# One wait for half a ring of gathers, and a bound that leaves blank rows unread, in a graph and expert layer

## The chip, the cores and the metric

The program runs on one core of a Trainium2 chip. The metric is the time of one execution on the device, in microseconds (us). Three runs of the kernel before took 4110.11, 4114.44 and 4123.5 us; the median is 4114.44 us.

## The reference, cut to what matters

The input is 3125 nodes of 256 floats and 50000 edges (src, dst, type). The program makes a graph network of three message-passing layers and then a top-2 mixture of eight experts. All times discussed here lie in the graph layers. For each edge the query row of its src meets the key row of its dst, head against head (4 heads of 64), and the softmax over heads weighs the value row of the dst; the sums go to the src node:

```python
Q = (h @ Wq.T + bq).reshape(-1, H, DH)
K = (h @ Wk.T + bk).reshape(-1, H, DH)
V = (h @ Wv.T + bv).reshape(-1, H, DH)
scores = jnp.einsum('ehd,egd->ehg', Q[src], K[tgt]) / jnp.sqrt(jnp.float32(DH))
attn = jax.nn.softmax(scores, axis=-1)
msg = jnp.einsum('ehg,egd->ehd', attn, V[tgt]).reshape(-1, HID)
msg = msg + Ee[et]
proj = msg @ Wo.T + bo
return jax.ops.segment_sum(proj, src, num_segments=n_nodes)
```

## The kernel before, in words

**Sorting.** At the start the edges are placed by their src node into windows of 16 nodes. A window's edges fill tiles of 128 places; a tile belongs to one window. There are 588 tiles per layer (EB = 147 blocks of UB = 4 tiles), 75264 places for 50000 edges. Counted from the src array of the inputs, 492 tiles hold edges (the last tile of a window is often nearly full or nearly empty), and the last 96 tiles hold none. The places are filled by scattering codes into `rec_d`, which is first filled with `c_blank` (L363, L1704): a blank place gets a code below REAL, and its index, `rec[:, :, 0]` (L998), is an ordinary row number, spread over the nodes. A blank place has a zero row in `onehot`, so what it gathers is weighed with zero.

**A layer's edge phase** (`e_phase`, one function per engine) goes over the 588 tiles in turns of 24 tiles, that is 12 pairs (PAIRS) or 6 blocks of two pairs. It runs as a loop of turns on each engine, with the instructions of a turn written out in a fixed order, and semaphores between the engines.

- GpSimd (POOL) gathers the key and value rows of a tile, 128 rows of 2 KB from `kv_d` in HBM into one of 24 tiles of the ring `kv` (`half`, L549 to L561; the gather is L554). The indices of half a turn, 12 tiles, stand in `gidx`, copied from `rec` (L547). A pair of ring tiles may be gathered anew once the pair that lay there a turn ago has been aggregated (`agg_done`, wait at L552 for each pair). `hold` is a wait and an increment of a spare semaphore.
- TensorE (PE), per pair p: it transposes the keys of pair p + 1 (`keys`, L1426, after `gathered`), aggregates pair p - LAG, with LAG = 4 (`aggregate`, L1449, which releases the ring tiles through `agg_done`), adds the mask of pair p (L1432) and makes its scores (L1439, after ScalarE's copy of the keys).
- ScalarE (ACT), per pair: copies the transposed keys from PSUM (L1216), spreads the queries (L1211, L1212), and once per block takes the exponentials (L1221), in one order.
- VectorE (DVE), per block of two pairs: two maxima over the scores (L766), the softmax in small steps (L772 to L793), two products that spread the weights (L799), four sums into the windows' accumulators (L816). Once per turn it loads 24 window numbers into registers (L806).

The steps of pair p on PE, in the order of the turn:

```python
for p in range(pairs):
    if p + 1 < pairs:
        keys(p + 1, here[(p + 1) * 2 // PAIRS])
    elif not last:
        keys(0, ahead)
    if p >= LAG or not first:
        aggregate((p - LAG) % PAIRS, at[p], read[p])
    scores(i, p, at)
```

So the last pair of the first half, pair 5, is aggregated in step 9, and pair 0 of the next turn is transposed in step 11; pair 11 is aggregated in step 3 of the next turn, right behind the transposes of pair 4, and pair 6 is transposed in step 5.

**Between layers** (`uq_phase`) the nodes are updated and new keys and values are written to `kv_d`; the arena holds other tiles there. After the third layer come a final part (`uf_phase`), the routing, the experts and the combination. The change touches the start too: `sel_sy` is a constant of 48 partitions loaded last of the constants, and four memsets open VectorE's program (L643 to L646).

Of the kernel before, what the change touches and what calls it, by code (L numbers as in the profile page):

```python
# [22 lines left out]
P = 128  # L23
N, D, H, DH, E, L = 3125, 256, 4, 64, 50000, 3
NT = -(-N // P)
NP = NT * P
G = 5
NG = NT // G
W = 16
NW = NP // W  # L30
# [6 lines left out]
KS = CH - MP  # L37
SY = 3 * W
REAL = 65536
UB = 4  # L40
TURN = 6
EB = -(-(E + -(-N // W) * (P - 1)) // (P * UB))
EP = 2 * EB
ET = -(-EB * UB // 8) * 8
# [3 lines left out]
PAIRS = TILES // 2  # L48
# [13 lines left out]
TYPES = 4  # L62
# [14 lines left out]
def build(nc, A, out):  # L77
    ctx = ExitStack()
    with ctx:
# [27 lines left out]
        n_kv, n_qa, n_oh = TURN * UB * 2 * D, NW * W * H, ET * W // 2  # L107
        o_qa, o_oh = n_kv, n_kv + n_qa
        o_cnt = o_oh + 2 * n_oh
        arena = sb("arena", [P, o_cnt + NT * P])  # L110
# [3 lines left out]
        at_first = [8192]  # L114

        def first(shape, dt=F32):
            n = 1
            for k in shape[1:]:
                n *= k
            words = n * (2 if dt == BF16 else 4) // 4  # L120
            v = arena[:, at_first[0]:at_first[0] + words]
            at_first[0] += words
            assert at_first[0] <= n_kv
            v = v if dt == F32 else v.bitcast(dt)
            dims = "abc"[:len(shape) - 1]
            return v if len(shape) == 2 else v.rearrange("p (" + " ".join(dims) + ") -> p " + " ".join(dims), **dict(zip(dims, shape[1:])))
# [10 lines left out]
        cnt_w = first([P, HI, LO])  # L137
        cnt_d = first([P, CG, HI])
        blk = first([P, CG, HI])
        cnt_sy = first([P, NW])[0:SY]  # L140
        sel_sy = first([P, W, TYPES])[0:SY]
        notbelow = first([P, P], BF16)
        zerob = first([P, P], BF16)
        gidx = sb("gidx", [P, 2, HT], I32)
# [72 lines left out]
        at_st = 2 * G * 3 * D  # L217
# [77 lines left out]
        bank = [ctx.enter_context(nc.psum_tensor(f"bank{i}", [P, 512], F32)) for i in range(8)]  # L295
# [15 lines left out]
        S = namedtuple("Semaphores", names)(*[sem(n) for n in names])  # L311
# [28 lines left out]
        def hold(eng, s, value):  # L340

            eng.wait_ge(s, value)
            eng.sem_inc(S.spare, 1)
# [173 lines left out]
        def _(pool):  # L517
# [12 lines left out]
            for e in range(EC):  # L530
                if e % CH == 0:
                    pool.wait_ge(S.slot_ready, e // CH + 1)
                r = P if e < EF else ER
# [7 lines left out]
            def e_phase(l):  # L541
                for j in range(G):
                    hold(pool, kvo_stored[j], l * NG * 16 + 32)
                HP = PAIRS // 2

                def indices(i, h):
                    pool.tensor_copy(gidx[:, h, :], rec[:, ds(i * TILES + h * HT, HT), 0]).then_inc(S.idx_ready, 1)  # L547

                def half(i, h, after, landed, nxt):  # L549
                    hold(pool, S.idx_ready, pool.snap(l * HALVES + i * 2 + h + 1))  # L550
                    for p in range(h * HP, (h + 1) * HP):
                        hold(pool, S.agg_done, after[p])  # L552
                        for t in (2 * p, 2 * p + 1):
                            pool.indirect_dma_start(  # L554
                                kv[:, t // UB, t % UB, :], None, kv_d, bass.IndirectOffsetOnAxis(gidx[:, h, t - h * HT:t - h * HT + 1], 0),
                            ).then_inc(gathered[t], 16)
                        if p == (h + 1) * HP - 2 and nxt is not None:
                            for t in range((1 - h) * HT, (2 - h) * HT):
                                hold(pool, gathered[t], landed)
                            indices(nxt, 1 - h)  # L560

                def turn(i, last):
                    after = [pool.snap(l * EP + i * PAIRS + p + 1) for p in range(HP if last else PAIRS)]
                    half(i, 0, after, pool.snap((l * (NTURN - 1) + i) * 16), None if last else i)
                    if not last:
                        half(i, 1, after, pool.snap((l * NTURN + i + 1) * 16), i + 1)

                indices(0, 0)
                with nc.gpsimd.Fori(0, NTURN - 1) as i:
                    turn(i, False)  # L570
                turn(NTURN - 1, True)
# [70 lines left out]
        def _(dve):  # L642
# [1 line left out]
            dve.memset(epsc[:, 1:2], EPS * EPS).then_inc(S.chain_s, 1)  # L644
            dve.memset(wt_one[:, :], 1.0).then_inc(S.chain_s, 1)
            dve.memset(qbd[:, :, :, :], 0.0).then_inc(S.chain_s, 1)  # L646
            cs = [4]

            def link(ins):
                cs[0] += 1  # L650
# [12 lines left out]
            for e0, e1 in PIECES:  # L663
                for one_hot, f, n in ((oh_hi, hi_f, HI), (oh_wl, wl_f, LO)):
                    ins = dve.tensor_tensor(
                        one_hot[:, e0:e1, :], iotab[:, 0:n].unsqueeze(1).to_broadcast([P, e1 - e0, n]),
                        f[:, e0:e1].unsqueeze(2).to_broadcast([P, e1 - e0, n]), ALU.is_equal)
# [74 lines left out]
            for h, t in enumerate(halves):  # L742
                ins = dve.tensor_scalar(pe_flag[:, t], bank[h][:, 0:ET // 2], 1.0, float(REAL - 256), ALU.is_ge, ALU.mult)
            link(ins)
            for h, t in enumerate(halves):
                ins = dve.scalar_tensor_tensor(out=pe_flag[:, t], in0=bank[h][:, 0:ET // 2], scalar=256.0, in1=pe_flag[:, t],
                                               op0=ALU.mult, op1=ALU.add)
            link(ins)
            for h, t in enumerate(halves):
                ins = dve.tensor_tensor(pe_code[:, t], bank[2 + h][:, 0:ET // 2], pe_flag[:, t], ALU.add)  # L750
# [592 lines left out]
        def _(pe):  # L1343
            pe.wait_ge(S.const_landed, 16 * nconst)
            pe.wait_ge(S.start_ready, 1)
            mm = pe.matmul

            for k, (e0, e1) in enumerate(PIECES):
                pe.wait_ge(S.wincode_ready, k + 1)
                for e in range(e0, e1, CG):  # L1350
                    ins = mm(bank[0][:, 0:CG * HI], oh_wl[:, e:e + CG, :].rearrange("p k n -> p (k n)"),
                             oh_hi[:, e:e + CG, :].rearrange("p k n -> p (k n)"), start=(e == 0), stop=(e + CG == ECP))
            ins.then_inc(S.counted, 1)
            pe.wait_ge(S.counted, 2)
            for a in range(2):
                ins = mm(bank[2 + a][:, 0:HI * LO], ones2[:, a, :], cnt_w[:, :, :].rearrange("p h l -> p (h l)"), start=True, stop=True)
# [233 lines left out]
            for g in range(W // 2):  # L1590
                if g >= 4:
                    pe.wait_ge(S.cnt_copied, g - 3)
                for k in range(2):
                    ins = mm(bank[4 + g % 4][0:TYPES, k * NW:(k + 1) * NW], sel_sy[:, 2 * g + k, :], cnt_sy[:, :],
                             start=True, stop=True, skip_group_check=True)
                ins.then_inc(S.cnt_done, 1)
            edge_bias(0)
            pe.wait_ge(S.onehot_ready, 4)
            for c in range(NOB):
                if c >= 2:  # L1600
                    pe.wait_ge(S.oht_copied, c - 1)
                for k in range(min(8, ET // TG - 8 * c)):
                    t = (8 * c + k) * TG
                    ins = pe.transpose(bank_b[c % 2][:, k * P:(k + 1) * P],
                                       onehot[:, t:t + TG, :].rearrange("p t s -> p (t s)"), identb[:, :])
# [15 lines left out]
            for k in range(2):  # L1621
                pe.wait_ge(S.r_slots, k + 1)
                for t in range(NT):
                    r, c = min(P, N - t * P), k * NT + t
                    ins = mm(bank[5][:, 0:2 * MT], low[0:r, c, :], high[0:r, c].rearrange("p a m -> p (a m)"),
                             start=(c == 0), stop=(c == 2 * NT - 1), skip_group_check=True)
# [50 lines left out]
def constants():  # L1677

    bf = mybir.dt.np(BF16)
    r = np.arange(P)  # L1680
    before = (r[:, None] < r[None, :])
    mask = np.zeros((TG, W, TG, H, W, H), np.float32)
    for t in range(TG):
        for s in range(W):
            mask[t, s, t] = -BIG
            mask[t, s, t, :, s, :] = 0
    sel = np.zeros((3, W, W, TYPES), np.float32)
    for y in range(3):
        for s in range(W):
            sel[y, s, s, [y, TYPES - 1]] = 1  # L1690
    sel = sel.reshape(SY, W, TYPES)
    return {
        "c_ident": np.eye(P, dtype=np.float32), "c_identb": np.eye(P, dtype=bf),
        "c_below": before.astype(bf), "c_notbelow": (~before).astype(bf), 
        "c_blk": np.broadcast_to((r[:, None] // LO == np.arange(CG))[:, :, None], (P, CG, HI)).astype(np.float32),
        "c_sello": (r[:, None] % LO == np.arange(LO)).astype(np.float32),
        "c_ones2": np.stack([np.ones((P, P)), np.broadcast_to((r[:, None] // LO) % 2 == 0, (P, P))], 1).astype(np.float32),
        "c_iota": np.broadcast_to(np.arange(NW), (P, NW)).astype(bf),
        "c_tileid": np.arange(P * 5, dtype=np.float32).reshape(P, 5),
        "c_mask": mask[:, :, :, 0].reshape(P, TG, DH).astype(bf), "c_ones": np.ones((1, P), np.float32),  # L1700
        "c_zero": np.zeros((P, P), bf), "c_onesb": np.ones((P, P), bf),
        "c_valid": (r[:, None] + P * np.arange(NT) < N).astype(np.float32),
        "c_tileno": np.broadcast_to(np.arange(NT), (P, NT)).astype(bf),
        "c_blank": ((r[:, None] + P * np.arange(ET)) % N * W).astype(np.int32),  # L1704
        "c_iotat": np.broadcast_to(np.arange(ET, dtype=np.float32), (P, ET)),
        "c_iotas": np.broadcast_to(np.arange(REAL, REAL + W, dtype=np.float32), (P, W)),
        "c_selsy": sel,
        "c_tile0": r.astype(np.float32)[:, None],
        "c_iotax": np.broadcast_to(np.arange(X, dtype=np.float32), (P, X)),
        "c_scan0": np.broadcast_to(np.tile(np.arange(NT) > 0, X).astype(np.float32), (P, X * NT)),  # L1710
    }
# [54 lines left out]
```

## Time and profile before

| | |
|---|---|
| median of three runs | 4114.44 us (4110.11 to 4123.5) |
| the profiled execution, its time | 4118.04 us |
| its span, first to last instruction | 4116.2 us |
| mean granted TensorE clock | 0.922 |
| PE busy | 3503.3 us, 85% |
| DVE busy | 2770.2 us, 67% |
| POOL busy | 2356.4 us, 57% |
| ACT busy | 2187.6 us, 53% |
| gathers of the graph layers (L554) | 1764, 1794.5 us busy |

A row of the timeline gives the start in us from the span's first instruction, the duration, the engine, the line, the operation, what it writes and reads, how many instructions are merged, and in brackets the idle time of the engine before it with what ended it. A row of the line groups gives the count, the busy time, the mean of one in ns, and the idle time before. A source row gives the shortest, median and longest duration in ns. In the window table each engine has its busy us and its count, then the granted clock, the share of the DMA engines and GB/s.

### The profile page before, as it was taken

How to read it: one execution, taken by the hardware profiler on the slowest of the kernel's cores; microseconds unless marked ns; L12 is line 12 of the kernel's file. 1: busy time of each engine (PE TensorE's matmuls, PEld its weight loads, DVE VectorE, ACT ScalarE, POOL GpSimd, SP SyncE). 2: the span in 40 equal slices, each digit the busy share in tenths (PEclk: the TensorE clock that was granted, in tenths of full speed). 3: DMA queues.
4: the chain of work that ended last, by engine and by line, in shares of the span. 5: the costliest groups of instructions: out<-in, count | busy, mean ns of one | idle time of the engine just before them, and what ended most of it. 6: DMA issues, size and time to landing. Idle time of an engine off the chain costs nothing.

```text
span 4116.2 us, 102014 instructions
## 1 busy us (share of the span) xinstructions
PE 3503.3 (85%) x32589; PEld 2736.1 (66%) x32590; DVE 2770.2 (67%) x7720; ACT 2187.6 (53%) x6734; POOL 2356.4 (57%) x2505
## 2 busy tenths in 40 slices
PE   5889868888888898889889898888988988699990
PEld 2444647777777657777777756777777766489990
DVE  6777458888888747888888846888888863400002
ACT  3888755555555455555555545555555532144440
POOL 3777147777777327777777616777777722111114
PEclk9788989999999899999999989999999987599995
DMA  2000257666666337666666525666666632255544
GB/s 70 0 1 0 90 155 197 190 185 189 186 185 189 97 128 205 195 195 189 187 187 184 158 87 174 194 194 191 190 187 183 189 114 88 78 187 187 179 146 130
DMA packets 235803, 623.92 MB, mean 152 GB/s; under 512 B 48864, under 2 KB 99181, under 8 KB 227374
## 3 DMA queue, kind: packets, MB, share of 16 engines
q0 software_dynamic: 153920, 476.57, 41.3%
q1 hardware_dynamic: 81790, 146.21, 10.6%
q8 instruction: 46, 0.75, 0.1%
q14 instruction: 47, 0.39, 0.0%
HBM read 572.55 MB, written 50.37 MB: 151 GB/s over the span
## 4 chain that ended last, share of the span: by engine, by line
DVE 32%; PE 24%; issue 17%; DVEq 7%; ACT 3%; POOL 2%; DMA 1%; POOLq 0%; ACTq 0%; SPq 0%
DVE sc L766 12%; DVE arena L816 6%; PE bank L1639 5%; PE bank L1651 5%; DVEq L806 3%; DVE sm L783 2%; ACT ex L1221 2%; DVE rc L788 2%; DVE sx L777 2%; DVE at_s L793 2%; PE bank L1483 2%; PE bank L1410 2%; PE bank L1439 2%; DVE att L799 2%; DVEq L814 2%
## 5 line engine op out<-in xcount | busy, mean ns | idle before, releaser
L554 POOL DMA_INDIRECT arena<-kv_d,gidx x1764 | 1794.5, 1017 | 609.7 <-issue 449.8
L1439 PE MATMUL bank<-qbd,kt_s 128*128 128x128 f32 x7056 | 999.2, 286 | 277.5 <-ACT kt_s L1216 271.6
L1439 PEld LDWEIGHTS bank<-qbd,kt_s 128*128 128x128 f32 x7056 | 913.5, 196 | 423.6 <-ACT kt_s L1216 410.8
L799 DVE TENSOR_TENSOR att<-at_s,arena 128x512 f32<-128x512 f32 x882 | 613.6, 696 | 90.3 <-DVE at_s L793 75.9
L1449 PE MATMUL bank<-att,arena 128*64 128x64 f32 x14112 | 618.5, 231 | 18.4 <-DVE att L799 9.6
L1221 ACT ACTIVATE ex<-sx 128x64 f32<-128x64 f32 x441 | 113.0, 256 | 958.6 <-DVE sx L777 958.5
L1449 PEld LDWEIGHTS bank<-att,arena 128*64 128x64 f32 x14112 | 497.3, 140 | 172.6 <-issue 148.2
L766 DVE TENSOR_REDUCE sc<-bank 128x32 f32<-128x512 f32 x882 | 568.8, 687 | 55.9 <-PE bank L1439 42.2
L1426 PE MATMUL bank<-ident,arena 128*128 128x128 f32 x3528 | 555.0, 279 | 27.2 <-DMA arena<-kv_d,gidx 25.9
L1216 ACT ACTIVATE kt_s<-bank 128x512 f32<-128x512 f32 x882 | 519.8, 589 | 29.4 <-PE bank L1426 24.2
L816 DVE TENSOR_TENSOR arena<-bank,arena 64x64 f32 x1764 | 393.6, 223 | 164.7 <-PE bank L1449 95.3
L1211 ACT ACTIVATE qbd<-arena 64x64 f32 x1764 | 441.4, 250 | 88.9 <-issue 78.6
L1212 ACT ACTIVATE qbd<-arena 64x64 f32 x1764 | 449.5, 255 | 20.5
L1426 PEld LDWEIGHTS bank<-ident,arena 128*128 128x128 f32 x3528 | 426.0, 145 | 41.6 <-DMA arena<-kv_d,gidx 24.9
L535 POOL DMA_INDIRECT rec_d<-arena x241 | 296.9, 1232 | 135.6 <-issue 77.7
L1432 PE MATMUL bank<-maskc,arena 128*128 128x512 bf16 x882 | 347.6, 394 | 0.0
L1119 DVE TENSOR_TENSOR arena<-bank,arena 128x256 f32<-128x256 f32 x56 | 23.8, 425 | 396.1 <-PE bank L1651 396.1
L577 POOL COPY arena<-arena 64x256 f32<-64x256 f32 x150 | 62.2, 414 | 263.5 <-PE bank L1484 166.5
L1639 PE MATMUL bank<-xT,arena 128*128 128x128 f32 x1792 | 211.7, 277 | 0.0
L1639 PEld LDWEIGHTS bank<-xT,arena 128*128 128x128 f32 x1792 | 207.1, 194 | 0.1
L1651 PE MATMUL bank<-arena 128*128 x896 | 202.6, 379 | 0.0
L712 DVE CUSTOM_DVE_ANT_0 arena<-bank,arena 128x200 f32<-128x200 f32 x391 | 143.5, 367 | 83.8 <-PE bank L1375 64.7
(233 smaller groups left out, 4085.2 us busy)
## 6 DMA issues: line engine op xcount, KB each, us to landing
arena<-in_pack SPq DMA_DIRECT2D x56, 1030.0 KB, 5.1
arena<-kv_d,gidx POOLq DMA_INDIRECT x1764, 3.7
kv_d<-arena SPq DMA_DIRECT2D x50, 256.0 KB, 2.0
xin<-hid_d SPq DMA_DIRECT2D x75, 128.0 KB, 2.0
arena<-in_w SPq DMA_DIRECT2D x8, 1024.0 KB, 6.0
y_d<-arena SPq DMA_DIRECT2D x56, 128.0 KB, 3.4
kv_d<-arena SPq DMA_DIRECT2D x5, 1280.0 KB, 5.1
hid_d<-arena SPq DMA_DIRECT2D x50, 128.0 KB, 2.0
```

What stands on the lines that cost most here:

```text
L554: pool.indirect_dma_start(kv[:, t // UB, t % UB, :], None, kv_d, bass.IndirectOffsetOnAxis(gidx[:, h, t - h * HT:t - h * HT + 1], 0),).the ...
L766: dve.tensor_reduce(sc[:, p // 2 % 2, 2 * (p % 2):2 * (p % 2) + 2], bank[p % 3][:, :].rearrange("p (t g s h) -> p t g h s", t=2, g=H, s=W) ...
L799: dve.tensor_tensor(att[:, q, u:u + 2].rearrange("p t s g h -> p t s (g h)"), at_s[:, q, u:u + 2].rearrange("p t g h -> p t (g h)").unsque ...
L816: dve.tensor_tensor(a.rearrange("p (h s) -> p h s", h=H), bank[5 + p % 3][u * DH:(u + 1) * DH, 0:DH].rearrange("p (s h) -> p h s", h=H), a ...
L1211: act.activation(qbd[0:DH, p % 4, u, 0:64], q, ACT.Copy)
L1212: act.activation(qbd[DH:P, p % 4, u, 64:128], q, ACT.Copy)
L1216: act.activation(kt_s[:, p % 2], bank[3 + p % 2][:, :].rearrange("p (u c n) -> p u c n", u=2, n=P), ACT.Copy).then_inc(S.kT_ready, 1)
L1426: ins = pe.transpose(bank[3 + p % 2][:, o:o + P], kv[:, t // UB, t % UB, c * P:(c + 1) * P], ident[:, :])
L1439: ins = mm(bk[:, o:o + P], kt_s[:, p % 2, u, c, :], qbd[:, p % 4, u, :], start=False, stop=(c == KC - 1), skip_group_check=True)
L1449: ins = mm(bank[5 + p % 3][r:r + DH, 0:DH], kv[:, b, u, D + g * DH:D + (g + 1) * DH], att[:, b % 2, u, :, g, :], start=(g == 0), stop=(g = ...
L1639: ins = mm(bank[1 + 2 * (p % 2) + h // 4][:, (h % 4) * P:(h % 4 + 1) * P], w1s[:, p, c * HID + h * P:c * HID + (h + 1) * P], xT[:, p % 2, ...
L1651: ins = mm(bank[5 + p % 2][:, 0:D], hs[:, p % 2, h, :], w2r[:, ds(e, 1), h, :].squeeze(1), start=(h == 0), stop=(h == HC - 1))
```

## The change

Six edits, made together.

1. `c_blank` becomes one constant: every blank place carries index 4095 in place of a row number. `kv_d` has 3200 rows (NP).
2. Each gather of the edge phase gets a bound: an index above NP - 1 is skipped without an error, so that the place keeps what the ring tile held before.
3. The wait on `agg_done` is taken out of the loop over pairs. One wait per half turn stands ahead of its 12 gathers, for the last pair of that half of the ring.
4. Three memsets (212, 196 and 504 columns of the arena) are put at the head of VectorE's program, so that ring tiles which no gather has filled hold zeros, and the first chained step counts 7 instead of 4.
5. `sel_sy` gets 128 partitions in place of 48, the new ones zero, and the matrix products read its first 48.
6. The list `after` of waited values shrinks to one per half.

```diff
+BLANK = 4095
@@ build
+        at_c = at_first[0]
         cnt_sy = first([P, NW])[0:SY]
-        sel_sy = first([P, W, TYPES])[0:SY]
+        sel_sy = first([P, W, TYPES])
@@ gpsimd, e_phase
                 def half(i, h, after, landed, nxt):
                     hold(pool, S.idx_ready, pool.snap(l * HALVES + i * 2 + h + 1))
+                    hold(pool, S.agg_done, after[h])
                     for p in range(h * HP, (h + 1) * HP):
-                        hold(pool, S.agg_done, after[p])
                         for t in (2 * p, 2 * p + 1):
                             pool.indirect_dma_start(
                                 kv[:, t // UB, t % UB, :], None, kv_d, bass.IndirectOffsetOnAxis(gidx[:, h, t - h * HT:t - h * HT + 1], 0),
+                                bounds_check=NP - 1, oob_is_err=False,
                             ).then_inc(gathered[t], 16)
@@
                 def turn(i, last):
-                    after = [pool.snap(l * EP + i * PAIRS + p + 1) for p in range(HP if last else PAIRS)]
+                    after = [pool.snap(l * EP + i * PAIRS + (h + 1) * HP) for h in range(1 if last else 2)]
@@ vector
             dve.memset(qbd[:, :, :, :], 0.0).then_inc(S.chain_s, 1)
-            cs = [4]
+            for n0, n1 in ((at_st + NT * 12, 8192), (at_c, at_c + NW), (at_first[0], n_kv)):
+                dve.memset(arena[:, n0:n1], 0.0).then_inc(S.chain_s, 1)
+            cs = [7]
@@ tensor
-                    ins = mm(bank[4 + g % 4][0:TYPES, k * NW:(k + 1) * NW], sel_sy[:, 2 * g + k, :], cnt_sy[:, :],
+                    ins = mm(bank[4 + g % 4][0:TYPES, k * NW:(k + 1) * NW], sel_sy[0:SY, 2 * g + k, :], cnt_sy[:, :],
@@ constants
-    sel = sel.reshape(SY, W, TYPES)
+    sel = np.concatenate([sel.reshape(SY, W, TYPES), np.zeros((P - SY, W, TYPES), np.float32)])
-        "c_blank": ((r[:, None] + P * np.arange(ET)) % N * W).astype(np.int32),
+        "c_blank": np.full((P, ET), BLANK * W, np.int32),
```

## Rows read from the trace of the kernel before

**Rows 1.** Windows, the three edge phases: busy us of each engine, clock, DMA, GB/s.
```profile
600.00:1400.00 800.00, 704.00 (x8289) 584.19 (x8288) 687.98 (x1860) 452.61 (x1569) 576.71 (x608) 0.98 0.66 185
1570.00:2370.00 800.00, 704.08 (x8275) 583.97 (x8276) 684.91 (x1853) 450.46 (x1563) 585.87 (x610) 0.98 0.66 185
2535.00:3335.00 800.00, 708.15 (x8286) 586.02 (x8284) 684.73 (x1851) 451.11 (x1564) 587.94 (x611) 0.98 0.66 186
```

**Rows 2.** Line groups of 1100 to 1400 us.
```profile
L554 POOL DMA_INDIRECT arena<-kv_d,gidx x200 | 201.2, 1006 | 75.8 <-issue 52.0 <-PE bank L1449 23.2 <-POOL gidx L547 0.6
L1439 PE MATMUL bank<-qbd,kt_s 128*128 128x128 f32 x853 | 120.8, 285 | 37.3 <-ACT kt_s L1216 36.5
...
L766 DVE TENSOR_REDUCE sc<-bank 128x32 f32<-128x512 f32 x108 | 69.6, 687 | 1.7
L1426 PE MATMUL bank<-ident,arena 128*128 128x128 f32 x424 | 65.0, 277 | 0.0
```

**Rows 3.** Timeline of DVE: two blocks' first rows, and the same row one turn apart.
```profile
1200.32 0.22 DVE L816 TENSOR_TENSOR arena<-bank,arena 64x64 f32 x1 [1.38 <-PE bank L1449]
...
1212.46 1.29 DVE L766 TENSOR_REDUCE sc<-bank 128x32 f32<-128x512 f32 x2
...
1217.82 1.29 DVE L766 TENSOR_REDUCE sc<-bank 128x32 f32<-128x512 f32 x2
...
1234.04 0.22 DVE L816 TENSOR_TENSOR arena<-bank,arena 64x64 f32 x1 [1.36 <-PE bank L1449]
```

**Rows 4.** Source L806, 600 to 1400 us: the load of the window numbers, ns.
```profile
L806 DVEq TENSOR_LOAD <-wid x24: 1599/1608/1632, 626.0 to 1399.9; - x24
```

**Rows 5.** Source L554, whole span: durations in ns, waiters, issue to landing.
```profile
L554 POOL DMA_INDIRECT arena<-kv_d,gidx x1764: 943/949/2356, 562.7 to 3312.8; - x196
...
  PE bank L1426: 25.9, 35
...
DMA to landing us min/median/max: 3.2/3.7/4.1
```

**Rows 6.** DMA queues: packets, MB, share of 16 engines.
```profile
q0 software_dynamic: 153920, 476.57, 41.3%
```

**Rows 7.** Source L535, the scatters: all carry 128 places but the last, which has 80.
```profile
L535 POOL DMA_INDIRECT rec_d<-arena x241: 903/972/3848, 54.5 to 432.0; - x121
```

**Rows 8.** Timeline of POOL: first and tenth gather of a half; gathers behind waits.
```profile
709.52 0.95 POOL L554 DMA_INDIRECT arena<-kv_d,gidx  x1 [0.30 <-issue]
...
721.41 1.30 POOL L554 DMA_INDIRECT arena<-kv_d,gidx  x1 [0.31 <-issue]
...
1196.95 0.95 POOL L554 DMA_INDIRECT arena<-kv_d,gidx  x1 [0.30 <-PE bank L1449]
...
1208.86 0.95 POOL L554 DMA_INDIRECT arena<-kv_d,gidx  x1 [1.40 <-PE bank L1449]
```

**Rows 9.** Timeline of PE, 719 to 725 us: keys, aggregate and scores of successive steps.
```profile
719.13 0.69 PE L1449 MATMUL bank<-att,arena 128*64 128x64 f32 x16
719.75 0.39 PE L1432 MATMUL bank<-maskc,arena 128*128 128x512 bf16 x1
720.72 1.16 PE L1439 MATMUL bank<-qbd,kt_s 128*128 128x128 f32 x8 [0.58 <-ACT kt_s L1216]
721.72 0.60 PE L1426 MATMUL bank<-ident,arena 128*128 128x128 f32 x4
...
723.98 0.60 PE L1426 MATMUL bank<-ident,arena 128*128 128x128 f32 x4
724.51 0.69 PE L1449 MATMUL bank<-att,arena 128*64 128x64 f32 x16
```

**Rows 10.** Timeline of PE, 1204 to 1212 us, after a long wait.
```profile
1204.50 1.66 PE L1439 MATMUL bank<-qbd,kt_s 128*128 128x128 f32 x8 [1.81 <-ACT kt_s L1216]
1205.95 1.06 PE L1426 MATMUL bank<-ident,arena 128*128 128x128 f32 x4
1206.94 1.12 PE L1449 MATMUL bank<-att,arena 128*64 128x64 f32 x16
...
1210.68 1.05 PE L1439 MATMUL bank<-qbd,kt_s 128*128 128x128 f32 x8
```

**Rows 11.** Timeline of DVE, first 15 us.
```profile
1.30 0.91 DVE L646 MEMSET qbd<- 128x1024 f32 x1 [0.16 <-issue]
5.30 0.06 DVE L656 MEMSET arena<- 128x1 f32 x1 [3.09 <-DMA arena<-in_edges]
...
14.84 12.48 DVE L665 TENSOR_TENSOR arena<-iotab,arena 128x1248 bf16<-128x1248 bf16 x8 [7.76 <-DMA arena<-in_c_selsy]
```

**Rows 12.** Sources L799 and L766, whole span: shortest, median, longest in ns.
```profile
L799 DVE TENSOR_TENSOR att<-at_s,arena x882: 684/693/768, 588.6 to 3340.1; 128x512 f32<-128x512 f32 x177
...
L766 DVE TENSOR_REDUCE sc<-bank x882: 679/691/694, 583.3 to 3336.9; 128x32 f32<-128x512 f32 x177
```

## The prediction

> **What bounds the kernel now.** I read the windows of the three edge phases first [rows 1]. There PE is busy for 704 to 708 us of 800 and DVE for 685 to 688, so both look near their limit, while the DMA engines are at 0.66 and POOL at about 580. Busy shares alone don't decide, so I went on to the line groups [rows 2]. PE's idle time stands before the scores (37.3 us in 300) and is ended by ScalarE's key copies; before the transposes, the only PE instructions that wait for a gather, it is 0.0. DVE's maxima, which wait for PE's scores, show 1.7 us. So PE waits for the side of DVE and not the other way round: ScalarE makes its copies and its exponentials in one order, and the exponentials wait for DVE.
>
> The timeline of DVE closes it [rows 3]. A block of two pairs begins at 1212.46 and the next at 1217.82, 5.36 us later, with no wait for another engine between. One turn after the row at 1200.32 the same row stands at 1234.04: a turn takes 33.72 us, six blocks and one bubble of 1.4 us. The bubble is named as PE's, but PE's sum for that step was long done; what stands there is the load of 24 register values, 1.6 us on DVE's sequencer [rows 4]. DVE in its fixed order is the bound, **16.86 us per half turn**, and gathers are not. In the whole span PE's transposes waited for gathers for 25.9 us [rows 5].
>
> **The bound on the index.** It takes bytes from the DMA queue. Of 75264 places per layer 25264 are blank, a third, so of the 153920 packets of the software queue [rows 6] some 45000 to 55000 should go. At a DMA share of 0.66, off the path, this is worth nothing directly. What it can do is land a nearly empty tile sooner.
>
> POOL still issues 1764 gathers. The price of a place can be read from the scatters [rows 7]: the last one carries 80 places and takes 903 ns, the usual one 128 places and 972 ns, so 48 places are 69 ns, 1.44 ns each. If a skipped place costs nothing, a tile with edges (26 blanks on average) gets cheaper by 0.04 us. If the check costs as much again as the place, every gather gets dearer by 128 x 1.44 = 0.18 us. No row shows a gather with a bound. I take 0, which is nearest to the many rows at 943 to 949 ns [rows 5], and keep -0.04 and +0.18.
>
> **The one wait for half a ring.** Nothing is won on POOL by dropping five of six waits: its sequencer runs ahead, and the idle time between two gathers is 0.30 us with or without a wait between them [rows 8]. What moves is the moment of the first gather. Before, pair 0 could be gathered as soon as pair 0 of the turn before was aggregated. Now it waits for pair 5, and the other 11 gathers of the half and the copy of the next indices queue behind that wait on POOL. PE's transposes wait for them.
>
> The first pair of a half is late at once. From the end of an aggregate (719.13 + 0.69 = 719.82) to the transposes two steps on (723.98) PE takes 4.16 us [rows 9]. POOL starts 0.80 us after an aggregate's end (1206.94 + 1.12 = 1208.06, gather at 1208.86) [rows 8, 10], its second gather 1.25 us later, and a gather lands 3.7 us after its start [rows 5]. That makes 5.75 us, against 4.16 + 0.27 for the second tile: 1.3 us late. By itself this is covered: a step of PE without a wait takes 2.26 us (721.72 to 723.98) [rows 9] where DVE leaves 16.86 / 6 = 2.81, and PE's scores are done 1.4 us before DVE reads them (1210.68 + 1.05 = 1211.73, against the second half of the maxima at 1212.46, at 1213.1) [rows 3, 10].
>
> The fifth pair closes a loop. Its transposes stand in step 3 right ahead of the aggregate of pair 11, and that aggregate releases the other half, whose fifth pair stands ahead of the aggregate of pair 5, and so on. One round:
> - 0.80 us from the aggregate's end to the first gather [rows 8, 10];
> - 11.89 us from the first gather of a half to its tenth (709.52 to 721.41) [rows 8];
> - 3.7 us for the tenth to land (3.2 to 4.1) [rows 5];
> - 0.27 us for the last two transposes and 0.69 us for the aggregate [rows 9].
>
> The sum is **17.35 us**, 0.49 us more than DVE's 16.86, and a loop that is longer than the bound becomes the bound. With a landing of 3.2 us it is 16.85: nothing lost. At the other end stands the clock: after PE waited 1.81 us, its four transposes took 1.06 and the aggregate 1.12 us [rows 10], which puts 0.7 us on the last term, so 1.2 us lost per half. Waits of 0.58 us are followed by full-speed rows [rows 9], and PE's wait ahead of the tenth tile is of that size, so I take 0.55, near the plain sum.
>
> It counts where both tiles of the fifth pair are filled. Counted from the src array, 41 of a layer's 49 halves hold edges, 2 of them start with a free ring, and in 14 the ninth or tenth tile holds under 32 rows, lands sooner and closes the gap. That leaves 25, or 75 in three layers: 75 x 0.55 = **41 us**.
>
> **The small edits.** The memsets cover 912 columns; one of 1024 took 0.91 us, and DVE then waits 3.09 us for the edges [rows 11]: hidden, and 0.8 us if that cover were gone. `sel_sy` adds 20 KB to the last of 25 constants, whose landing ends a wait of 7.76 us [rows 11]; a whole further load's share of it would be 0.3 us: I take 0. SP issues as many DMAs as before, and PE's products with `sel_sy` stay the same.
>
> **Sum.** The profiled execution took 4118.0 us for a span of 4116.2; + 41 gives 4159. The median of the three runs is 3.6 us lower: 4114.4 + 41 = 4155 us.
>
> **Rivals.**
>
> *No change.* If gathers land in 3.2 us, as some do [rows 5], or come out cheaper by the 0.04 us, the round is 16.5 to 16.85 and DVE stays the bound. For it: a third of the rows goes, so the queue is emptier. Against it: a full tile behind a full tile moves the same bytes. Time: 4107 to 4126.
>
> *A dearer gather.* A round holds nine pitches and the tenth gather's own time, so it grows by ten times the extra, in nearly all of the 141 halves that wait, blank ones too. At 0.09 us that is 141 x 0.9 = 127 on top of 41: 4282. At 0.18 it is 254: 4409. Nothing in the rows speaks for it but the missing price.
>
> *A gather with a branch for each place.* With every gather as long as the longest row, 2.36 us [rows 5], a pitch would be 2.66 us and a round 0.8 + 23.9 + 5.1 + 0.96 = 30.8; 141 x 13.9 us more is about 6075 us. At 1.44 ns a place [rows 7] the generation doesn't look like code that branches for each place, so I give it little. The Trainium skill (GPSIMD Engine Reference, Performance versus the Vector engine) puts data-dependent branching at about 12 cycles per element; at the 1.2 GHz it gives for this engine that would be an estimate of 1.28 us more per gather and about 5990 us in all. No run here has shown a gather with a bound.
>
> *Rows moved all the same.* If the bound doesn't skip, the nearly empty and the blank halves lose too: 141 x 0.55 = 78, 4192 us, with the packets at 153920.
>
> *Faster.* DVE is the bound, so only shorter DVE instructions gain. If traffic into SBUF is what lengthens them, and every spread and maximum fell to its shortest row, this gives 882 x 9 ns + 882 x 12 ns = 18 us [rows 12], 4096 us. It decides only if nearly all of them fall; against it, the maxima read PSUM, where no gather writes.
>
> **How the numbers follow.** About 0.3%, 12 us, is what a measurement of this kernel can tell from no change. Chances: the round of 17.35 us (4127 to 4210) 0.45, no change 0.27, a dearer gather 0.15, a branch for each place 0.02, rows moved all the same 0.05, faster 0.06. The forecast is the first. The range goes from 4104, which holds no change, to 4300, which holds the low clock's end (75 x 1.2 = 90, 4204) and the milder half of the dearer gather; it leaves out the faster case and the gathers dearer than 0.1 us.
>
> **What would show it.** Right: POOL's gather rows come in runs of 12 at a pitch of 1.25, with an idle time of about 1 us ended by the aggregates before each run; PE's transposes show idle time ended by the gathers, some 0.5 to 1.5 us at two places of a turn, where they now show 0.0; PE's idle time ahead of the scores shrinks; DVE's maxima show waits for the scores; a turn with edges takes 34.3 to 35.5 us, the last four turns of a layer 33.7. The packets of the software queue fall by about a third. Wrong: a turn still at 33.7 with DVE never waiting (no change), gather rows over 1.0 us (dearer), packets unchanged (not skipped), or DVE rows shorter by 10 ns each (faster).

## The result, and the profile after

The change makes the kernel slower: 4196.49 us median of 8 runs (4189.94 to 4204.08), against 4117.89 us for 8 runs of the kernel before (4099.31 to 4123.5). The ratio is 1.0198, with a 95% interval of 1.0181 to 1.0216. That is 79 us, where 41 were forecast; the time itself lies inside the range that was given, 4104 to 4300.

| | before | after |
|---|---|---|
| the profiled execution, its span, us | 4116.2 | 4200.0 |
| mean granted TensorE clock | 0.922 | 0.925 |
| PE, DVE, POOL busy, us | 3503, 2770, 2356 | 3521, 2777, 2378 |
| edge phase, first gather to last aggregate, three layers | 846.8, 837.1, 837.5 | 873.9, 866.9, 868.4 |

No engine has more work to speak of. The three edge phases grew by 27.1, 29.8 and 30.9 us, 87.8 together; the rest of the span was 4 us shorter, which is within what it varies by from run to run (its last part alone took between 763 and 774 us in the runs shown here). So the place to look is a turn of the edge phase. One with edges takes 35.0 us, where it took 33.72 [rows 3].

The windows of two edge phases of the kernel after; columns as in [rows 1]:

```profile
600.00:1400.00 800.00, 689.57 (x8015) 562.49 (x8015) 666.32 (x1796) 438.36 (x1522) 571.16 (x595) 0.98 0.45 123
1610.00:2410.00 800.00, 684.89 (x7979) 558.28 (x7981) 661.91 (x1783) 435.91 (x1514) 576.28 (x596) 0.99 0.44 122
```

By their counts PE, DVE and ACT do 3 to 4% fewer instructions in the same 800 us, at an unchanged clock and at a DMA share that fell from 0.66 to 0.45. When every engine has become less busy, a loop through several of them is the first thing to look for.

The line groups of 1100 to 1400 us of the kernel after show where the idle time went; beside [rows 2]:

```profile
L556 POOL DMA_INDIRECT arena<-kv_d,gidx x212 | 216.8, 1022 | 80.9 <-issue 56.3 <-PE bank L1454 21.8 <-POOL gidx L549 2.9
L1444 PE MATMUL bank<-qbd,kt_s 128*128 128x128 f32 x848 | 115.0, 279 | 7.8 <-ACT kt_s L1221 7.7
...
L1431 PE MATMUL bank<-ident,arena 128*128 128x128 f32 x422 | 78.0, 285 | 31.2 <-DMA arena<-kv_d,gidx 30.3
L771 DVE TENSOR_REDUCE sc<-bank 128x32 f32<-128x512 f32 x104 | 67.9, 687 | 8.1 <-PE bank L1444 6.3
```

PE's idle time has moved from the scores (37.3 us before, 7.8 now) to the transposes (0.0 before, 31.2 now), and the gathers end it. DVE's maxima, which waited for 1.7 us in all, now wait for 8.1, mostly for the scores. Over the whole span the transposes' waits for gathers grew from 25.9 us [rows 5] to 329.0. In a half whose tiles are all well filled, 1.4 us of them stand ahead of the first pair and 1.0 us in small pieces ahead of the next four, as PE catches up with the gathers; the last piece stands right ahead of the tenth tile, in 61 of the 75 such halves.

One round of the loop, on the timelines of POOL and of PE in the kernel after:

```profile
1138.38 1.00 POOL L556 DMA_INDIRECT arena<-kv_d,gidx  x1 [1.68 <-PE bank L1454]
1139.68 1.00 POOL L556 DMA_INDIRECT arena<-kv_d,gidx  x1 [0.30 <-issue]
...
1150.25 1.00 POOL L556 DMA_INDIRECT arena<-kv_d,gidx  x1 [0.30 <-issue]
...
1155.94 1.00 POOL L556 DMA_INDIRECT arena<-kv_d,gidx  x1 [2.00 <-PE bank L1454]
```

```profile
1136.81 0.69 PE L1454 MATMUL bank<-att,arena 128*64 128x64 f32 x16
...
1154.03 0.44 PE L1431 MATMUL bank<-ident,arena 128*128 128x128 f32 x2 [0.38 <-DMA arena<-kv_d,gidx]
1154.40 0.69 PE L1454 MATMUL bank<-att,arena 128*64 128x64 f32 x16
```

The aggregate ends at 1137.50 and the first gather starts at 1138.38 (0.88 later); the tenth starts at 1150.25 (11.87); the last transposes that need it start at 1154.03 (3.78); the aggregate behind them ends at 1155.09 (1.06), and the next half's first gather follows at 1155.94. The sum is 17.59 us, against the 16.86 that DVE needs. The aggregates name the wait ahead of both first gathers, and the aggregate's 0.69 us after PE's wait of 0.38, against the 1.12 of [rows 10], shows that the low clock plays no part in this round.

The gathers by themselves, over the whole span (the view by source line: shortest, median and longest in ns; who waited for them, in us and times; issue to landing):

```profile
L556 POOLq MOVE  x1764: 29/29/38, 567.5 to 3410.6; - x196
L556 POOL DMA_INDIRECT arena<-kv_d,gidx x1764: 992/998/2339, 568.3 to 3420.2; - x196
...
  PE bank L1431: 329.0, 519
...
DMA to landing us min/median/max: 2.1/3.4/4.7
```

A gather with a bound takes 998 ns instead of 949 [rows 5], and an instruction of 29 ns stands ahead of each. The packets, by the page of the kernel after:

```profile
DMA packets 235884, 469.03 MB, mean 112 GB/s; under 512 B 86687, under 2 KB 137004, under 8 KB 227454
...
q0 software_dynamic: 153920, 321.66, 27.9%
```

A third of the bytes is gone, 476.57 to 321.66 MB, and a third of the queue's time, 41.3 to 27.9%; but not one packet is gone [rows 6]. A gather has 64 packets of two rows each, 1764 x 64 = 112896 in all (when every row is skipped, below, the packets under 512 B rise by about as many), and two skipped rows leave a small packet: those under 512 B rose by 37823, from 48864 to 86687, about half of the 3 x 25264 = 75792 rows skipped.

### The profile page after: what moved, and what is told of

The parts are those of the page before. It is cut to its first block, busy times and chain, and to the rows that moved or that the text cites. A ratio compares the mean times of both kernels' runs of the same rounds, so it can differ in the third digit from the quotient of the medians.

```text
span 4200.0 us, 102326 instructions
## 1 busy us (share of the span) xinstructions
PE 3521.1 (84%) x32589; PEld 2724.7 (65%) x32590; DVE 2777.2 (66%) x7723; ACT 2186.3 (52%) x6734; POOL 2377.5 (57%) x2505
## 2 busy tenths in 40 slices
DMA packets 235884, 469.03 MB, mean 112 GB/s; under 512 B 86687, under 2 KB 137004, under 8 KB 227454
## 3 DMA queue, kind: packets, MB, share of 16 engines
q0 software_dynamic: 153920, 321.66, 27.9%
## 4 chain that ended last, share of the span: by engine, by line
PE 31%; issue 23%; DMA 11%; POOL 10%; DVE 8%; POOLq 1%; DVEq 1%; ACT 1%; ACTq 0%; SPq 0%
DMA arena<-kv_d,gidx 10%; POOL arena L556 9%; PE bank L1644 5%; PE bank L1656 5%; PE bank L1454 4%; PE bank L1444 3%; PE bank L1431 3%; DVE sc L771 2%; PE bank L1415 2%; PE bank L1488 2%; DVE arena L821 1%; PE bank L1489 1%; PE bank L1409 1%; PE bank L1437 1%; PE bank L1536 1%
## 5 line engine op out<-in xcount | busy, mean ns | idle before, releaser
L556 POOL DMA_INDIRECT arena<-kv_d,gidx x1764 | 1814.8, 1029 | 720.9 <-issue 460.7
L1444 PEld LDWEIGHTS bank<-qbd,kt_s 128*128 128x128 f32 x7056 | 954.7, 197 | 75.8 <-ACT kt_s L1221 52.9
L1444 PE MATMUL bank<-qbd,kt_s 128*128 128x128 f32 x7056 | 960.9, 280 | 35.4 <-ACT kt_s L1221 35.0
L1431 PE MATMUL bank<-ident,arena 128*128 128x128 f32 x3528 | 670.5, 288 | 338.8 <-DMA arena<-kv_d,gidx 329.0
L1431 PEld LDWEIGHTS bank<-ident,arena 128*128 128x128 f32 x3528 | 409.2, 144 | 492.9 <-DMA arena<-kv_d,gidx 473.0
L771 DVE TENSOR_REDUCE sc<-bank 128x32 f32<-128x512 f32 x882 | 577.5, 688 | 138.9 <-PE bank L1444 124.3
```

The lines of the kernel that those rows point to most:

```text
L556: pool.indirect_dma_start(kv[:, t // UB, t % UB, :], None, kv_d, bass.IndirectOffsetOnAxis(gidx[:, h, t - h * HT:t - h * HT + 1], 0), boun ...
L771: dve.tensor_reduce(sc[:, p // 2 % 2, 2 * (p % 2):2 * (p % 2) + 2], bank[p % 3][:, :].rearrange("p (t g s h) -> p t g h s", t=2, g=H, s=W) ...
L1431: ins = pe.transpose(bank[3 + p % 2][:, o:o + P], kv[:, t // UB, t % UB, c * P:(c + 1) * P], ident[:, :])
L1444: ins = mm(bk[:, o:o + P], kt_s[:, p % 2, u, c, :], qbd[:, p % 4, u, :], start=False, stop=(c == KC - 1), skip_group_check=True)
```

## The experiments

Theory: the one wait makes the loop of the prediction, and every part of the 79 us is in that loop. Rivals: the bound makes gathers dearer and that alone delays the work; the rows' bytes or their landing set the pace; some other engine does. All edits are to the kernel after, unless it says otherwise; `...` in a diff stands for what is left out, the list `after` of waited values above all, which follows the waits.

**The bound alone, with the old wait for each pair.**

```diff
-                    hold(pool, S.agg_done, after[h])
                     for p in range(h * HP, (h + 1) * HP):
+                        hold(pool, S.agg_done, after[p])
...
```

> The bound and everything else of the change, but with the wait on the aggregate for each pair again. Theory (the half wait closes a round of 17.5 us per half, longer than DVE's 16.86; the bound itself is free): 4118 us, within 12 of the kernel before, a turn of 33.7 us, PE's transposes with no wait for gathers. Rival (the gathers with a bound are what costs, by their generation or by the packets of skipped rows): about 4197 us, as the change has it.

Measured: 4112.13 us, ratio 0.9995 (0.9986 to 1.0005). Its line groups of 1100 to 1400 us:

```profile
L556 POOL DMA_INDIRECT arena<-kv_d,gidx x201 | 209.1, 1040 | 68.4 <-issue 47.4 <-PE bank L1454 19.2 <-POOL gidx L549 1.8
...
L771 DVE TENSOR_REDUCE sc<-bank 128x32 f32<-128x512 f32 x108 | 69.6, 686 | 1.7
L1431 PE MATMUL bank<-ident,arena 128*128 128x128 f32 x424 | 65.8, 280 | 0.0
```

The gathers are as dear as in the kernel after, yet the transposes wait for none and DVE is the bound again. With slack ahead of them, the dearer gathers cost nothing here, and a third of the bytes gains nothing. The rival of dearer gathers as a cause by itself falls.

**The wait alone, on the kernel before**, without the bound and with the old blank places.

```diff
+                    hold(pool, S.agg_done, after[h])
                     for p in range(h * HP, (h + 1) * HP):
-                        hold(pool, S.agg_done, after[p])
...
```

> The kernel before with one wait per half ring and nothing else: blank rows are gathered as before. Theory: all 141 halves that wait have full landings of 3.7 us, a round of 0.86 + 12.0 + 3.7 + 1.05 = 17.6 us, 0.74 x 141 = 104 us more: 4205 to 4235 us, more than the change, since nothing lands sooner. Rival (the bound costs): 4118 us.

Measured: 4194.69 us, ratio 1.02 (1.0179 to 1.0221), 81 us over the kernel before and below what was expected. From its source view over the whole span:

```profile
  PE bank L1426: 332.4, 623
...
DMA to landing us min/median/max: 3.3/3.7/5.4
```

The terms of its round, as means over the halves, are 0.80 + 11.86 + 3.74 + 1.05 = 17.45 us, 0.1 over the prediction's 17.35. All halves have it, full ones, nearly empty ones and blank ones alike (17.4 to 17.5), as every row is moved. That is 0.59 us over DVE's 16.86 in 141 halves, 83 us, and the edge phases of this run grew by 83. So the wait alone makes the loss.

**Bound checked, nothing skipped**: the blank places get their old row numbers back.

```diff
-        "c_blank": np.full((P, ET), BLANK * W, np.int32),
+        "c_blank": ((r[:, None] + P * np.arange(ET)) % N * W).astype(np.int32),
```

> The change with the old row numbers in the blank places, so that the bound is checked in every gather and skips nothing. It parts the price of the check from what skipping gives back. If the check is what makes the round 0.2 us longer than without it (17.64 against 17.44 us) and skipping is what lets thin and blank tiles land sooner: 0.86 + 12.03 + 3.74 + 1.05 = 17.7 us in all 141 halves, 0.82 x 141 = 115, about 4225 us. If skipping itself is what costs: about 4195 us, as with the wait alone.

Measured: 4224.93 us, as expected; ratio 1.0278 (1.0261 to 1.0296), 114 us over the kernel before (4111.1 us beside it). The page's packets and, from the source view of 600 to 1300 us, the gathers:

```profile
q0 software_dynamic: 153920, 476.57, 39.2%
```

```profile
L556 POOL DMA_INDIRECT arena<-kv_d,gidx x472: 993/1000/1504, 605.1 to 1299.6; - x158
```

All bytes are back, and the gathers are as long as in the kernel after. So the 50 ns are the check, not the skipping. The check costs 4225 - 4195 = 30 us on top of the wait, and the skipping then gives back 4225 - 4196 = 28 us; by the differences to the kernel before (114, 81 and 79 us) it is 33 and 35, so both are known to a few us only.

**No row gathered at all.** Every index is made 4095, so that all places are skipped; the messages of the edges are left out. All 1764 gathers are still issued.

```diff
-            dve.tensor_scalar(rec[:, :, 0], rec_code, 4, 4095, ALU.arith_shift_right, ALU.bitwise_and).then_inc(S.rec_ready, 1)
+            dve.tensor_scalar(rec[:, :, 0], rec_code, 4, 4095, ALU.arith_shift_right, ALU.bitwise_or).then_inc(S.rec_ready, 1)
```

> The change with every index out of bounds, so that no row is gathered in the edge phase: the messages are left out, all 1764 gathers are still issued. Theory: a blank tile lands in 2.2 us, the round is 0.86 + 12.0 + 2.2 + 1.05 = 16.1 us, under DVE's 16.86: 4118 us, within 15. Rival (the generation of a gather with a bound is dearer): still 4180 us or more, as the number of gathers is the same.

Measured: 4107.96 us, ratio 0.9993 (0.9978 to 1.0008). The page:

```profile
DMA packets 235884, 162.43 MB, mean 40 GB/s; under 512 B 161840, under 2 KB 212157, under 8 KB 227454
...
q0 software_dynamic: 153920, 15.06, 2.9%
```

The wait, the check and every packet are there; what is gone is all of the rows' 462 MB, and with it 1.3 us of the landing: its median is 2.1 us, against 3.4 in the kernel after. The loss is gone too, and DVE at 33.7 us a turn is the bound. So the landing is a term of the loop that decides, and below DVE's pace fewer bytes win nothing here.

**A small wait for five of six pairs.** The half waits once for its fifth pair, and its last pair waits for itself.

```diff
+                        if p % HP in (0, HP - 1):
+                            hold(pool, S.agg_done, after[2 * h + p % HP // (HP - 1)])
...
```

> The change, but the wait ahead of a half is for the pair before its last (the fifth), and its last pair has a wait of its own. Theory: the round now ends at the fourth pair's transposes, the eighth gather, one step of PE earlier: 0.86 + 9.3 + 3.6 + 1.05 = 14.8 us, below 16.86, so the whole loss is gone: 4118 us, within 15. Rival (fewer waits and 10 gathers in a burst crowd the queue, or the bound costs): 4160 to 4197 us.

Measured: 4110.38 us, ratio 0.9994 (0.9984 to 1.0003). The first gather of a half now starts, in most halves, 0.4 to 1.4 us before the end of the aggregate of the last pair, instead of 0.86 after it. That is 1.3 us or more off a loop that was 0.7 too long, and all of the loss is gone. The transposes of 1100 to 1400 us:

```profile
L1432 PE MATMUL bank<-ident,arena 128*128 128x128 f32 x428 | 68.2, 280 | 2.6 <-DMA arena<-kv_d,gidx 2.6
```

**The aggregate ahead of the keys** in PE's step, with the one wait kept. The release no longer stands behind the transposes of the other half's fifth pair.

```diff
                     for p in range(pairs):
+                        if p >= LAG or not first:
+                            aggregate((p - LAG) % PAIRS, at[p], read[p])
                         if p + 1 < pairs:
                             keys(p + 1, here[(p + 1) * 2 // PAIRS])
                         elif not last:
                             keys(0, ahead)
-                        if p >= LAG or not first:
-                            aggregate((p - LAG) % PAIRS, at[p], read[p])
```

> The change, with PE's step in another order: the aggregate stands ahead of the next pair's transposes instead of behind them. Theory: the aggregate that frees the other half no longer waits for the tenth gather but for the eighth and one more set of scores: 0.86 + 9.3 + 3.6 + 0.3 + 1.2 + 0.7 = 16.0 us, under 16.86: 4118 to 4135 us, with POOL waiting as in the change. Rival (the loss is the lateness of the first pair of a half, not the round): 4190 us or more, as the first pair comes as late as before.

Measured: 4112.7 us, ratio 1.0001 (0.999 to 1.0012). Line groups of 1100 to 1400 us:

```profile
L556 POOL DMA_INDIRECT arena<-kv_d,gidx x211 | 215.8, 1023 | 71.2 <-issue 57.4 <-PE bank L1454 11.0 <-POOL gidx L549 2.7
...
L1431 PE MATMUL bank<-ident,arena 128*128 128x128 f32 x427 | 73.5, 290 | 1.1 <-DMA arena<-kv_d,gidx 1.0
```

POOL is untouched, with the wait, the check and the twelve gathers in a row; only the order of two calls on PE differs. The transposes' waits fall from 31.2 to 1.1 us. By itself this run doesn't part the loop from the lateness of a half's first pair: the new order also puts one more aggregate (0.69 us) and one more pair of transposes (0.60) ahead of that pair's, which covers most of its 1.3 us. What parts them is the wait right ahead of the tenth tile in 61 of 75 full halves: behind it comes only the aggregate that POOL waits for, so each term of the round follows on the one before it without slack. The loop closes where the prediction put it.

**Both waits one pair later**, which lengthens the loop by one step of PE.

```diff
-                    after = [pool.snap(l * EP + i * PAIRS + (h + 1) * HP) for h in range(1 if last else 2)]
+                    after = [pool.snap(l * EP + i * PAIRS + (h + 1) * HP + 1) for h in range(1 if last else 2)]
```

> The change with both waits one pair later: the first half waits for pair 6 of the turn before, the second for pair 0 of its own turn. Theory: the round now ends at the twelfth gather of a half: 0.86 + 11 x 1.33 + 0.2 + 3.6 + 1.05 = 20.3 us, 3.45 us over DVE's 16.86 in 117 halves with edges and 2.0 in 24 blank ones: + 450, about 4570 us, a turn of 40.6. Rival (the loss comes from the bound or from fewer waits): 4197 to 4230 us.

Measured: 4600.01 us, ratio 1.1194 (1.1161 to 1.1228), some 30 us over what was expected. Its line groups of 1100 to 1400 us:

```profile
L1431 PE MATMUL bank<-ident,arena 128*128 128x128 f32 x348 | 68.5, 319 | 59.4 <-DMA arena<-kv_d,gidx 59.4
...
L771 DVE TENSOR_REDUCE sc<-bank 128x32 f32<-128x512 f32 x88 | 58.1, 688 | 56.2 <-PE bank L1444 54.8
```

A full half takes 20.50 us, 2.85 more than after, and a blank one 18.71, 2.0 more. Over the 141 halves the mean round rose from 17.41 to 20.16 us, which is 388 of the 403 us by which this kernel is slower than the kernel after. So what is put into the loop is paid in every round. Part of the step is not the wait's own: the granted clock fell from 0.98 to 0.85 in 600 to 1400 us, and after longer waits PE's aggregates take up to 1.12 us in place of 0.69.

**What would a shorter bound bring?** The other bound, DVE, has a bubble of 1.4 us a turn behind one load of 24 registers [rows 3, 4]. I cut that load into six of four, one in each block, in four kernels: before, after, the one with the small wait, and the bound alone. The edit is the same in all of them.

```diff
-                def windows(i):
-                    dve.load(wreg, wid[0:1, ds(i * TILES, TILES)])
+                def windows(i, j, first, last):
+                    a = 4 * (j - 1) % TILES
+                    n = TILES - a if last and j == 2 else 4
+                    if j or not first:
+                        dve.load(wreg[a:a + n], wid[0:1, ds(i * TILES + 4 * (j - 1), n)])
...
-                        if 2 * j + 2 == LAG:
-                            windows(i)
+                        windows(i, j, first, last)
```

On the kernel before:

> The kernel before with VectorE's load of 24 window numbers cut into six loads of 4, one per block. If DVE is the bound with no slack, the bubble of 1.37 us per turn shrinks to six pieces of 0.1 us or less: 0.8 to 1.3 us x 73 turns = 55 to 95 us less, 4025 to 4065 us, as long as POOL keeps up with 16.1 us per half. If PE or the gathers bound it together with DVE: within 15 of 4118.

Measured: 4054.37 us, ratio 0.9866 (0.9836 to 0.9896). The source view of the load (600 to 1400 us), and the first rows of three blocks on DVE's timeline:

```profile
L809 DVEq TENSOR_LOAD <-wid x145: 340/344/1348, 599.7 to 1384.0; - x145
```

```profile
1201.26 1.29 DVE L766 TENSOR_REDUCE sc<-bank 128x32 f32<-128x512 f32 x2
...
1206.70 1.29 DVE L766 TENSOR_REDUCE sc<-bank 128x32 f32<-128x512 f32 x2
...
1212.17 1.29 DVE L766 TENSOR_REDUCE sc<-bank 128x32 f32<-128x512 f32 x2
```

Block follows block at 5.44 and 5.47 us, and a turn takes 32.7 to 33.0 us. That is 0.8 us less than before, not the whole 1.4: behind each small load DVE stands idle for some 0.11 us, where a block of before without a load has 0.03. On the kernel after:

> The same cut in the changed kernel. If the round over the gathers is the bound in it, a faster DVE gains nothing in halves with edges and only the blank ones gain: 4180 to 4197 us. If DVE is still the bound: 55 to 95 us less, 4100 to 4140 us.

Measured: 4189.79 us, ratio 1.0193 (1.0163 to 1.0223). A turn with edges stays at 35.0 us (median), while a blank half goes from 16.81 to 16.43. DVE got faster and the halves with edges did not care: there the loop is the bound, and DVE no longer. The transposes and the maxima of 1100 to 1400 us show it:

```profile
L1433 PE MATMUL bank<-ident,arena 128*128 128x128 f32 x419 | 81.9, 288 | 38.0 <-DMA arena<-kv_d,gidx 35.0
...
L771 DVE TENSOR_REDUCE sc<-bank 128x32 f32<-128x512 f32 x104 | 68.4, 688 | 13.9 <-PE bank L1446 12.2
```

With the small wait for five of six pairs:

> The change with its wait moved to the fifth pair and with the load of window numbers cut in six. The round is 14.8 us, so DVE is the bound at 32.6 us a turn or POOL at 12 gathers: 4050 to 4065 us if a gather with a bound keeps the pitch of 1.25 us, 4070 to 4110 if its 50 ns come on top of the pitch, as POOL then needs 16.9 us per half.

Measured: 4058.36 us, ratio 0.9867 (0.9845 to 0.9888). With the bound alone:

> The bound with the wait for each pair, and the load cut in six: 4050 to 4065 us if the bound leaves POOL's pitch alone, and a little under the cut load without the bound if the rows not moved relieve layers 2 and 3, where POOL had become the bound; 4070 to 4110 if the 50 ns come on top of the pitch.

Measured: 4056.44 us, ratio 0.987 (0.9853 to 0.9887). The three without the long loop stand within 4 us of each other, all 1.3% under the kernel before. The fastest versions found therefore have the cut load; neither the bound nor fewer waits add anything to it that these runs show.

## Why the prediction was right or wrong

**Right: the bound of before, the mechanism, its place and its sign.** That gathers were not the bound (the bound alone, with a third of the bytes gone: same time), that a wait for half a ring closes a loop through the fifth pair (PE waits for the tenth tile in 61 of 75 full halves, and moving the wait or the release takes the loss away), that DVE waits next, and the size of the wait by itself: 17.45 us measured without the bound, 17.35 summed from rows of before. That the 0.55 us taken came so near the 0.59 measured is in part luck. The plain sum gave 0.49 and was raised for a low clock that doesn't show; what the sum lacked was 0.05 in the landing and 0.09 from the tenth tile's transposes to the end of the aggregate. The turn of 35.0 us lies in the 34.3 to 35.5 that was given. The small edits cost nothing that shows: the bound alone carries them all and runs as before.

**Wrong: the price of the bound, taken as 0.** Between the ends -0.04 and +0.18 us the prediction took the value of the unbounded rows. Measured are +0.05 us on the median row and 29 ns of POOL's sequencer ahead of it. In the round, with nothing skipped, it shows as 0.06 more from the aggregate to the first gather (0.80 to 0.86) and 0.13 more to the tenth (11.85 to 11.98). The rule "ten times the extra" put too much on it: ten times 0.05 would be 0.5, but the mean row grew by about 0.03 only, as the mean pitch in the loop was longer than 1.25 already. Still, 0.2 us in 141 halves are the 30 us between the wait alone and the bound that skips nothing. A full half of the kernel after takes 17.65, which is 0.79 lost and not 0.55: 75 x 0.24 = 18 us more than forecast.

**Wrong: that a nearly empty tile "lands sooner and closes the gap".** The 42 halves with such a tile were counted as losing nothing. They take 17.39 us, 0.53 lost, 22 us in all. The tile does land sooner: nearly empty ones behind full ones took 2.7 us (median; the trace has the landing of second and eleventh tiles only), full ones 3.5. What failed is the step from there to the gap. In 24 of the 42 halves the nearly empty tile is the ninth, and the tenth, for which the loop waits, is full; they take 17.44. In the other 18, with the tenth nearly empty, PE doesn't wait for it in a single one, but they still take 17.32. Their waits stand ahead of the first three pairs. That fits the rows of before, though no run tests it by itself: a pair earlier, its gathers come two pitches earlier (2.6 us) and its transposes one step of PE earlier (2.26 us [rows 9]), so the loop through it is only some 0.4 us shorter. Only blank halves keep DVE's pace (16.8); there a tile behind a blank one lands in 2.1 us.

Together: 75 x 0.79 + 42 x 0.53 = 59 + 22 = 81 us, of the 87.8 by which the edge phases grew in the profiled executions. The rest lies at the start of the layers: counted from a layer's first gather, DVE begins the layer's third half 1.6, 1.8 and 4.8 us later than before; the cause of that stays open. By cause, the wait alone costs 81, the check about 30, and the skipping gives back about as much, where the prediction counted on 66 halves x 0.55 = 36.

**Wrong: that some 45000 to 55000 packets go.** None went, and the third was taken of too many: only 112896 of the 153920 packets are the gathers'. That mark would have pointed to the rival of rows moved all the same, whose 4192 us were closer to the result than the forecast. It was not this rival: a third of the bytes went, and with the bound unused the time is 4225. Packets were the wrong thing to count; megabytes were the right one.

**The other rivals.** No change: the loop would have had to be 0.7 us shorter, which is what the small wait and the swapped calls did. A dearer gather: its mechanism is true in part, at 0.05 us on the row where it was priced at 0.09 and 0.18. A branch for each place: no gather's median comes near 2.36 us. The Trainium skill (GPSIMD Engine Reference, Performance versus the Vector engine) puts data-dependent branching at about 12 cycles per element, from which the prediction's estimate of 1.28 us more per gather came; the rows show 0.05 us more for 128 places, so that rule does not describe this instruction here. Faster: DVE's rows did not get shorter (687 ns the maxima before and after).

## What to carry to other kernels

A wait that is merged over half of a ring puts the burst that follows it, the landing and the release into one loop: add up wake, pitches, landing and release, and compare the sum with the bound's pace for half a ring. Once the loop is the longer of the two, every small price in it (here a check and a move, 0.2 us) is paid in each round. A tile that lands sooner helps only as far as the tiles ahead of it, each with a loop of its own, allow. Where such a loop is a little too long, look for the one step that can leave it: here either waiting one pair earlier or swapping two calls on PE gave back all of the 79 us. Before removing bytes or waits from engines with slack, look at the bound's own idle time: of 1.4 us a turn behind a register load, 0.8 came back by cutting it, 1.3% of the whole.

## What was not expected of the hardware

- Rows skipped by the bound leave their packets in the queue: 153920 packets at 321.66 MB with a third of the rows skipped and at 15.06 MB with all skipped. The empty ones are cheap: with all rows skipped the queue's share is 2.9%.
- A bound on the index costs 50 ns on a gather of 128 rows (949 to 998) and a move of 29 ns on POOL's sequencer, whether anything is skipped or not (1000 ns with nothing skipped, 998 with all).
- A load of 24 registers takes 1.6 us on DVE's sequencer [rows 4], one of four registers 0.34. Six of the small ones add up to more, 2.1 us, but spread over a turn they leave DVE idle for 0.11 us each, where the one load left 1.37.
